# A gated delta-rule layer with experts: the chain of gates and decays in two halves of 16 tiles

## What was changed

The chain is made once for each half of 16 tiles. The first half's gates are scaled on VectorE between the third and the fourth group of eight tiles; its other steps stand after the fourth group. The second half's gates are scaled when the last gate products are there, and its other steps stand between the first chunks of the loop. The gate products of the second half go into another bank, as do its sums and rows; the rows of a half have a tile of their own. The copies of the upper modulation rows move ahead of the third group, together with a clearing of `dec3`. -exp(A_log) is made ahead of the first half's gates. All `idle_products` of the first stage go. GpSimd's scaling of rk by the decays waits for each half on its own.

```diff
...
@@ -339,6 +340,18 @@
         def v_bank(n):
             return bank[4 if n == NCH - 1 else 2 + n % 2]
 
+        def half_tiles(h):
+            return slice(h * (NT // 2), (h + 1) * (NT // 2))
+
+        def logit_bank(h):
+            return bank[2 + 4 * h]
+
+        def decay_sums(h, which):
+            return bank[5 - 2 * h][:, which * NT:which * NT + NT // 2]
+
+        def dec_rows(h):
+            return bank[7 - 5 * h][0:3 * Q, 0:P]
+
         def rkT_bank(g):
             return bank[RKT_BANKS[g % len(RKT_BANKS)]]
 
@@ -526,10 +539,10 @@
                 pool.tensor_tensor(x_all[:, ts, :], x_all[:, ts, :], wkbe_all[:, ts, :], ALU.add).then_inc(s_base1, 1)
 
 
-            pool.wait_ge(s_tok, 1)
             pool.wait_ge(s_rk, NG)
             pool.wait_ge(s_base1, NG)
             for n in range(NCH):
+                pool.wait_ge(s_tok, 1 + n // (NCH // 2))
                 ts = slice(2 * n, 2 * n + 2)
                 pool.tensor_tensor(rke_all[:, ts, :], rk_all[:, ts, :],
                                    e_dec[:, ts].unsqueeze(2).to_broadcast([P, B, D]), ALU.mult).then_inc(s_rke, 1)
@@ -660,7 +673,29 @@
 
             rstd1(0)
             rstd1(1)
+            def gate_exps(h):
+                hs = half_tiles(h)
+                act.wait_ge(s_gz, h + 1)
+                act.activation(tok[:, 9:11, hs], tok[:, 9:11, hs], ACT.Exp, scale=-1.0)
+                link(act.activation(g_t0[:, hs], g_t0[:, hs], ACT.Exp, scale=-1.0))
+                act.activation(g_t0[:, hs], g_t0[:, hs], ACT.Ln, bias=one_t[:]).then_inc(s_ge, 1)
+
+            def decay_exps(h):
+                hs = half_tiles(h)
+                act.wait_ge(s_dec, h + 1)
+                act.activation(e_dec[:, hs], dec[:, hs], ACT.Exp)
+                act.activation(gam[:, hs], dec_sum[:, hs], ACT.Exp)
+                act.activation(d_dec[:, hs], g_t1[:, hs], ACT.Exp).then_inc(s_dece, 1)
+
+            def dec_t_copy(h):
+                act.wait_ge(s_dtp, h + 1)
+                act.activation(dec_t[h][:], dec_rows(h), ACT.Copy).then_inc(s_dt, 1)
+
             for i in range(4):
+                if i == 3:
+                    act.wait_ge(s_w, 16 * N_SMALL)
+                    act.activation(neg_a[:], alog[:], ACT.Exp).then_inc(s_nega, 1)
+                    gate_exps(0)
                 squares(i)
                 if i >= 2:
                     rkT_copy(i - 1)
@@ -669,20 +704,9 @@
                     rstd1(i + 2)
                 if i == 0:
                     rkT_copy(i)
-            act.wait_ge(s_w, 16 * N_SMALL)
-            act.activation(neg_a[:], alog[:], ACT.Exp).then_inc(s_nega, 1)
-            act.wait_ge(s_const, N_CONST)
-
-            act.wait_ge(s_gz, 1)
-            act.activation(tok[:, 9:11, :], tok[:, 9:11, :], ACT.Exp, scale=-1.0)
-            link(act.activation(g_t0, g_t0, ACT.Exp, scale=-1.0))
-            act.activation(g_t0, g_t0, ACT.Ln, bias=one_t[:]).then_inc(s_ge, 1)
-            act.wait_ge(s_dec, 1)
-            act.activation(e_dec, dec, ACT.Exp)
-            act.activation(gam, dec_sum, ACT.Exp)
-            act.activation(d_dec, g_t1, ACT.Exp).then_inc(s_dece, 1)
-            act.wait_ge(s_dtp, 1)
-            act.activation(dec_t[:], bank[4][0:3 * Q, 0:P], ACT.Copy).then_inc(s_dt, 1)
+            decay_exps(0)
+            dec_t_copy(0)
+            gate_exps(1)
 
             for n in range(NCH):
                 q = n % 2
@@ -696,8 +720,12 @@
                     ins = act.activation(lexp[:, q, b, :], bank[4 + q][:, c0 + P:c0 + 2 * P], ACT.Exp,
                                          bias=dec[:, t:t + 1], scale=-1.0)
                 ins.then_inc(s_l, 1)
-
-            act.wait_ge(s_tok, 1)
+                if n == 2:
+                    decay_exps(1)
+                if n == 4:
+                    dec_t_copy(1)
+
+            act.wait_ge(s_tok, 2)
             for n in range(NCH):
                 q = n % 2
                 act.wait_ge(s_pa, n + 1)
@@ -922,9 +950,6 @@
             bounded(2).then_inc(s_ga, 1)
             ln1_stats(2)
             h_of(1)
-            ln1_stats(3)
-            h_of(2)
-            h_of(3)
             dve.wait_ge(s_mod, 2)
             for b in range(B):
                 hi = bank[5 + 2 * b]
@@ -932,12 +957,65 @@
                 dve.tensor_scalar(mods[:, 4, b, :], hi[:, P:2 * P], 1.0, None, ALU.add)
                 ins = dve.tensor_copy(mods[:, 5, b, :], hi[:, 2 * P:3 * P])
             rows_there = done(ins)
+            after(rows_there)
+            dve.memset(dec3[:], 0.0).then_inc(s_hi, 1)
+
+
+            def gate_logits(h):
+                hs = half_tiles(h)
+                dve.wait_ge(s_logit, (h + 1) * NG // 2)
+                link(dve.tensor_tensor(z3[:, :, hs], logit_bank(h)[:, 0:3 * NT // 2].rearrange("p (t k) -> p k t", k=3),
+                                       nrm[:, hs].unsqueeze(1).to_broadcast([P, 3, NT // 2]), ALU.mult))
+                link(dve.tensor_scalar(z_alpha[:, hs], z_alpha[:, hs], dtb[:], None, ALU.add))
+                dve.scalar_tensor_tensor(g_t0[:, hs], z_alpha[:, hs], -1.0, z_alpha[:, hs], ALU.mult,
+                                         ALU.max).then_inc(s_gz, 1)
+                link(dve.tensor_scalar(g_t1[:, hs], z_alpha[:, hs], 0.0, None, ALU.max))
+
+            def decays(h):
+                hs = half_tiles(h)
+                dve.wait_ge(s_ge, h + 1)
+                link(dve.tensor_tensor(g_t1[:, hs], g_t1[:, hs], g_t0[:, hs], ALU.add))
+                dve.tensor_scalar(decay[:, hs], g_t1[:, hs], neg_a[:], None, ALU.mult).then_inc(s_decay, 1)
+                link(dve.tensor_scalar(tok[:, 9:11, hs], tok[:, 9:11, hs], 1.0, None, ALU.add))
+                link(dve.reciprocal(tok[:, 0:2, hs], tok[:, 9:11, hs]))
+                dve.tensor_tensor(beta_n[:, hs], beta[:, hs], nrm[:, hs], ALU.mult)
+
+            def sums(h):
+                hs = half_tiles(h)
+                dve.wait_ge(s_decp, h + 1)
+                dve.tensor_copy(dec[:, hs], decay_sums(h, 0))
+                dve.tensor_scalar(neg_dec[:, hs], decay_sums(h, 0), -1.0, None, ALU.mult)
+                link(dve.tensor_copy(dec_sum[:, hs], decay_sums(h, 1)))
+                dve.tensor_tensor(g_t1[:, hs], dec_sum[:, hs], dec[:, hs], ALU.subtract).then_inc(s_dec, 1)
+
+            def split(h):
+                hs = half_tiles(h)
+                link(dve.tensor_copy(dec3[:, 0, hs], dec[:, hs]))
+                link(dve.tensor_tensor(dec_res[:, 0, hs], dec[:, hs], dec3[:, 0, hs], ALU.subtract))
+                link(dve.tensor_copy(dec3[:, 1, hs], dec_res[:, 0, hs]))
+                link(dve.tensor_tensor(dec_res[:, 1, hs], dec_res[:, 0, hs], dec3[:, 1, hs], ALU.subtract))
+                dve.tensor_copy(dec3[:, 2, hs], dec_res[:, 1, hs]).then_inc(s_dec3, 1)
+
+            def token_scalars(h):
+                hs = half_tiles(h)
+                dve.wait_ge(s_dece, h + 1)
+                dve.tensor_tensor(beta_e[:, hs], beta[:, hs], e_dec[:, hs], ALU.mult).then_inc(s_tok, 1)
+
+            ln1_stats(3)
+            h_of(2)
+            dve.wait_ge(s_nega, 1)
+            dve.tensor_scalar(neg_a[:], neg_a[:], -1.0, None, ALU.mult).then_inc(s_nega, 1)
+            dve.wait_ge(s_nega, 2)
+            gate_logits(0)
+            h_of(3)
+            decays(0)
             dve.wait_ge(s_ga, 1)
-            after(rows_there)
             link(bounded(5))
             dve.tensor_tensor(gb_diff[:], mods[:, 5, 1, :], mods[:, 5, 0, :], ALU.subtract)
             dve.wait_ge(s_w, 16 * N_SMALL)
             dve.wait_ge(s_const, N_CONST)
+            sums(0)
+            split(0)
 
             dve.tensor_tensor(w_out_ga[:], w_out_sb[:].unsqueeze(1).to_broadcast([P, B, D]), mods[:, 2, :, :],
                               ALU.mult)
@@ -952,37 +1030,8 @@
                 dve.wait_ge(s_rkT, g)
                 dve.tensor_copy(rkT_all[:, :, 1 + 2 * P * g:1 + 2 * P * (g + 1)],
                                 rkT_bank(g)[:].rearrange("p (b w) -> p b w", b=B)).then_inc(s_rkT, 1)
-            dve.wait_ge(s_nega, 1)
-            dve.tensor_scalar(neg_a[:], neg_a[:], -1.0, None, ALU.mult).then_inc(s_nega, 1)
-            dve.wait_ge(s_nega, 2)
-
-
...
-            dve.wait_ge(s_dece, 1)
-            dve.tensor_tensor(beta_e, beta, e_dec, ALU.mult).then_inc(s_tok, 1)
-
+            gate_logits(1)
+            token_scalars(0)
 
             for n in range(NCH):
                 q = n % 2
@@ -996,6 +1045,14 @@
                     ins = dve.scalar_tensor_tensor(m_all[:, t, :], gram[:, b, 0:P], beta[:, t:t + 1],
                                                    lexp[:, q, b, :], ALU.mult, ALU.mult)
                 ins.then_inc(s_m, 1)
+                if n == 0:
+                    decays(1)
+                if n == 1:
+                    sums(1)
+                if n == 2:
+                    split(1)
+                if n == 3:
+                    token_scalars(1)
 
 
             dve.wait_ge(s_m, NCH)
@@ -1384,44 +1441,52 @@
```

(49 more changed lines are left out.)

## The program it belongs to

```python
h = layernorm(x) * (1 + ca) + sa                      # x: 2 x 2048 tokens x 128; ca, sa, ga, ... from c
gate = sigmoid(h @ W_gate.T);  beta = sigmoid(h @ W_beta.T)
decay = -exp(A_log) * softplus(h @ W_alpha.T + dt_bias)
rk = h / norm(h);  wk = rk shifted by one token       # in chunks (64 tokens here, 128 in the kernel, with the same result)
dec = cumsum(decay, within a chunk)
L_mask = exp(where(lower, dec_i - dec_j, -inf))
M = strict_lower((wk * beta) @ wk.T * L_mask);  A = inverse(I + M)
v = A @ (h @ W_write.T * beta);  wk_cumdecay = A @ (wk * beta * exp(dec))
for each chunk:                                       # the state S runs through the chunks
    v_new = v - wk_cumdecay @ S
    o = (rk * exp(dec)) @ S + ((rk @ wk.T) * L_mask) @ v_new
    S = S * exp(dec_last) + (wk * exp(dec_last - dec)).T @ v_new
x = x + ga * (x_in + (o * gate) @ W_out.T)            # x_in: the h above
h = layernorm(x) * (1 + cb) + sb
x = x + gb * expert_ffn(h)                            # 8 experts, each token goes to the one of largest affinity
```

## The kernel as it stood

| | |
|---|---|
| median of three runs | 327.45 us (326.55 to 327.74) |
| the profiled execution | 327.68 us, span 325.5 us |
| busy: TensorE, VectorE, ScalarE, GpSimd | 79%, 76%, 64%, 48% of the span |
| the chain that ended last, by engine | TensorE 43%, VectorE 27%, ScalarE 14%, issue 7%, DMA 3% |
| granted TensorE clock, 40 to 48 us, 48 to 56, 56 to 64, 64 to 72, 72 to 80 | 0.50, 0.93, 0.50, 0.88, 1.00 |
| mean of one of the 32 normalisations (L886) | 599 ns |

### Its profile

How to read it: one execution, slowest core, us unless ns; L and a number is a source line. 1 busy time by engine, 2 the same in 40 slices (tenths; PEclk the granted TensorE clock), 3 DMA queues, 4 the chain that set the end, 5 groups by cost and what they waited for, 6 DMA issues and landing times.

```text
span 325.5 us, 8062 instructions
## 1 busy us (share of the span) xinstructions
PE 257.5 (79%) x2167; PEld 216.4 (66%) x2168; DVE 248.1 (76%) x979; ACT 209.4 (64%) x729; POOL 156.1 (48%) x234
## 2 busy tenths in 40 slices
PE   0868297599666768999999988476899999999960
PEld 0325276477555557899989888341499999989950
DVE  3899997468899962379999999966178777777860
ACT  2086674399799942558897686563477777677720
POOL 6065562487486010033476766787034444444450
PEclk9965659599999967999999999857899999999995
DMA  7720000000000250000012722143323233333200
GB/s 199 193 83 1 0 2 0 0 3 1 0 0 4 62 198 2 2 0 3 19 52 70 275 81 69 41 141 111 85 76 99 83 95 90 99 85 90 81 30 0
DMA packets 20211, 20.57 MB, mean 63 GB/s; under 512 B 7616, under 2 KB 18116, under 8 KB 19920
## 3 DMA queue, kind: packets, MB, share of 16 engines
q1 hardware_dynamic: 17392, 13.78, 15.3%
q0 software_dynamic: 2784, 6.37, 5.5%
HBM read 12.56 MB, written 8.01 MB: 63 GB/s over the span
## 4 chain that ended last, share of the span: by engine, by line
PE 43%; DVE 27%; ACT 14%; issue 7%; DMA 3%; POOL 1%; SPq 1%; ACTq 1%; DVEq 0%
PE bank L1648 11%; PE bank L1658 10%; DVE h_all L886 5%; PE bank L1430 2%; ACT kd_all L710 2%; ACT wkbe_all L708 2%; ACT vb_all L717 2%; DMA x_all<-x 2%; PE bank L1526 2%; PE bank L1365 2%; PE bank L1533 2%; DVE ring L1085 2%; DVE h_all L894 1%; DVE h_all L891 1%; DVE st L871 1%
## 5 line engine op out<-in xcount | busy, mean ns | idle before, releaser
L606 POOL DMA_INDIRECT out<-h_all,vb_all x39 | 38.2, 978 | 52.7 <-DVE h_all L1304 51.2
L1658 PE MATMUL bank<-m_all,h_all 128*128 x312 | 42.3, 278 | 2.6 <-ACT h_all L837 1.2
L1648 PE MATMUL bank<-vb_all,rk_all 128*128 128x128 f32 x312 | 43.3, 282 | 0.0
L1283 DVE TENSOR_SCALAR h_all<-bank,b_sb 128x128 f32<-128x128 f32 x78 | 23.9, 347 | 24.5 <-PE bank L1648 18.0
L1658 PEld LDWEIGHTS bank<-m_all,h_all 128*128 128x128 f32 x312 | 37.9, 191 | 4.7 <-issue 4.6
L1648 PEld LDWEIGHTS bank<-vb_all,rk_all 128*128 128x128 f32 x312 | 37.8, 191 | 0.1
L589 POOL DMA_INDIRECT bucket<-work,slot_i x32 | 32.0, 1001 | 8.0 <-issue 7.7
L1365 PE MATMUL bank<-ones_bf,ident_bf 128*128 128x512 bf16 x93 | 32.0, 493 | 4.6 <-DVE h_all L894 2.3
L580 POOL TENSOR_TENSOR ring<-ring,mods 128x256 f32<-128x256 f32 x16 | 11.6, 726 | 43.7 <-DVE ring L1085 43.7
L830 ACT ACTIVATE vb_all<-bank,ln_b_sb,ln_g_sb 128x128 f32<-128x128 f32 x39 | 17.9, 459 | 20.5 <-PE bank L1640 18.1
L826 ACT ACTIVATE rk_all<-rkT_all 128x512 f32 x39 | 24.5, 633 | 6.7 <-issue 6.3
(11 more groups left out here) (253 smaller groups left out, 821.2 us busy)
## 6 DMA issues: line engine op xcount, KB each, us to landing
vb_all<-bucket SPq DMA_DIRECT2D x39, 130.0 KB, 2.1
x_all<-x SPq DMA_DIRECT2D x8, 256.0 KB, 5.4
rkT_all<-w_t SPq DMA_DIRECT2D x1, 2048.0 KB, 7.6
m_all<-w_t SPq DMA_DIRECT2D x1, 2048.0 KB, 8.5
bucket<-blank SPq DMA_DIRECT2D x1, 1040.0 KB, 5.7
out<-h_all,vb_all POOLq DMA_INDIRECT x39, 2.3
bucket<-work,slot_i POOLq DMA_INDIRECT x32, 2.8
h_all<-b SPq DMA_DIRECT2D x1, 512.0 KB, 4.3
```

What stands on the lines that cost most here:

```text
L606: pool.indirect_dma_start(out=out_rows, out_offset=bass.IndirectOffsetOnAxis(ap=tile_rows[u][:, COL_ID:COL_ID + 1].bitcast(U32), axis=0), ...
L1283: ins = dve.tensor_scalar(hidT[u % 2][:, c * P:(c + 1) * P], bank[2 + u % 2][:, c * P:(c + 1) * P], b1_sb[:, c:][:, bass.ds(e // P, 1)], 0 ...
L1648: ins = pe.matmul(bank[2 + 2 * half + u % 2][:, at * P:(at + 1) * P], w1_tile[:, u % 4, c * P:(c + 1) * P], zT[u % 2], start=True, stop=True)
L1658: ins = pe.matmul(bank[6 + u % 2][:, 0:D], hidT[u % 2][:, c * P:(c + 1) * P], w2_rows[:, c * D:][:, bass.ds(e, D)], start=(c == 0), stop=( ...
```

## Expected

VectorE's four groups of eight normalised tiles, then the chain of gates and decays, were taken as the bounds where the change acts. The sum was 327.45 + 0.5 + 2.5, about 330.5 us, range 326.8 to 333.5 us.

## Timing with the edit

The kernel with the change takes 333.18 us in the median (330.99 to 337.65 us, 4 runs), and the kernel before, run beside it, 327.06 us (326.55 to 327.74). The change makes the kernel slower, by 5.3 us by the ratio and by 6.1 us by the medians. The profiled execution took 333.29 us, with a span of 331.1 us against 325.5.

The account below looks back on a forecast made before the run.

Parts of the forecast that it names:

- The chain that goes: Between last gate products and chunk loop: 5.7 us uncovered, an estimated 1.2 us remaining, worth 4.5 us.
- VectorE's standstill: Ahead of the fourth group: VectorE waits some 6 us, normalisations take 2.1 us instead of 6.2, group ends about 4 us late.
- VectorE's queue behind the fourth group: First half's steps ahead of the last transposes' copies add up to 1 us; loop starts 0 to 1 us later.
- The clock: At the last gate products: without idle products they may stay at half clock, adding about 1 us at most.
- The loop: In the chunk loop: second half adds about 1 us to ScalarE, 3 us to VectorE, partly in gaps; counted 2.5 us.
- way to the other side: Fourth group and later VectorE steps regain standstill, second half hides in loop gaps: about 325.5 us; over 0.5% faster given 0.17.

## Looking back

### Why the prediction had the direction right and the size too small

The prediction was 330.5 us with a range up to 333.5; measured were 333.18 us against 327.06. It forecast 3 us of loss, and there were 5.3 us by the ratio and 6.1 by the medians. The main cause is where the split put its parts: VectorE stood still for 6.30 us ahead of the fourth group of tiles, and TensorE ran the second half's products in the middle of the loop, whose first eight chunks took 14.50 us instead of 10.32.

- **The chain that goes.** The prediction had 5.7 us between the last gate products and the loop, of which all but 1.2 us would go. From the gate products' end to the loop's first product it was 5.8 us, and is 0.9. This step held.
- **VectorE's standstill.** It said that the first half's scaling, put ahead of the fourth group of tiles, would make VectorE wait some 6 us for the gate products of tile 15 and for -exp(A_log), and that the group's normalisations would then take 2.1 us instead of 6.2 because GpSimd is through. The wait is 6.30 us, the normalisations take 2.14, and the group ends 3.3 us late, where 4 were forecast. With the scaling behind the fourth group alone, the kernel took 329.46 us, 3.7 less than with the change; in the traces 2.6 us of that are the earlier start of the loop and 1.25 us a shorter loop. This step held, and it is one of the two main causes.
- **VectorE's queue behind the fourth group.** "Up to 1 us" was too small: it grew by 2.4 us, although 1.4 us of copies had moved out of it. The first half's steps were priced by their own length, but two of them, on 16 columns, took 1.26 and 1.30 us while GpSimd worked, and further ones wait 0.52 us for the sums. So the loop started 2.1 us later, where 0 to 1 us were forecast.
- **The clock.** "About 1 us at most" for the lost idle products was mis-sized. The last sixteen gate products alone took 3.57 us instead of 2.15. In the kernel before, the loss of the idle products by itself cost 2.2 us (329.51 against 327.28). Six such products in a gap of TensorE took 2.6 us off a kernel with the two main causes mended (325.67 instead of 328.29), though the one execution of it that was traced gained nothing.
- **The loop.** This is the step that failed most. The prediction took ScalarE for the engine that limits the loop, added up the second half's work on ScalarE and VectorE, let part of it fall into gaps, and came to 2.5 us. TensorE's part and the clock in the loop it put at nothing. The loop's first eight chunks took 4.2 us more. Of these, 2.3 us are TensorE's: it runs the second half's sums and rows in the middle of its own order (1.0 us), waits there for steps that VectorE has only just reached (0.9 us, and 0.4 us that the trace does not divide), and the chunk's decay rows stand behind. The other 1.9 us are the clock: it was 0.50 until 76 us, where TensorE and not ScalarE set the pace, with 1.71 us for a chunk. With the same steps one or two chunks further back the clock rose at 68 to 70 us instead of 76 to 78, chunks 0 to 8 took 10.81 us, and the kernel 330.73 us.

So the measured loss has two main causes, each shown by an edit that takes it away: the standstill of VectorE (3.7 us in the median when taken away alone) and the place of the second half's products in TensorE's order (2.4 us alone, where the intervals overlap and the trace shows 3.7 us of the loop). Both mended, the kernel took 328.29 us, 4.9 us less than with the change and not 6.1, so they overlap in part. The missing idle products are the third, of like size to the second; their price inside the changed kernel was not measured by itself, as the run that put all of them back also held up the sums (334.38 us). That the measured time still lay under the range's upper end was luck: no term of the forecast stood for TensorE's products in the loop or for the loop's clock.

The forecast's way to the other side was that the fourth group would win back the standstill and the second half would hide in the gaps, for 325.5 us. Neither happened by itself. With the scaling behind the fourth group, the steps further back and six idle products in a gap, the kernel came to 325.67 us against 327.14 of the kernel before, a ratio of 0.9961 (0.9935 to 0.9987). So the shorter chain is probably worth something here. Six products more at such a place in the kernel before were not tried, so a part of this gain may be theirs.

### What to carry to other kernels

When a chain is split and one part is moved into an earlier stage, ask of each engine that works in order what its next instruction will wait for at the new place, and how long before that the wait's source was queued: a step is hidden only if it is queued well ahead of its use on every engine, and if the engine that runs it is not the one that sets the pace there. Price small instructions by what runs beside them, not by their own length. And work that nobody reads may be holding a clock: whoever removes it should look at the granted clock of the stretch behind it, and whoever puts it back should look at what stands in the queue behind it.

### What the runs showed of the hardware

A VectorE operation on 128 x 16 numbers can take as long as a GpSimd operation beside it. GpSimd's timeline in the changed kernel:

```profile
48.37 1.67 POOL L537 TENSOR_TENSOR wkbe_all<-h_all,mods 128x512 f32<-128x512 f32 x1 [6.29 <-DVE h_all L922]
...
50.12 1.26 POOL L539 TENSOR_TENSOR x_all<-x_all,wkbe_all 128x512 f32<-128x512 f32 x1
```

GpSimd's first operation ends at 50.04 us and its second at 51.38; VectorE's two small ones, which started at 48.81 and 50.11 us and took 1.26 and 1.30, end at 50.07 and 51.41. Where GpSimd is idle, steps of the chain on 16 columns take 0.17 to 0.23 us. The Trainium skill, "SBUF — State Buffer", section "SBUF: two separate sides", says that GpSimd and those operations of VectorE that need it (two inputs in SBUF, or a mode with two ports) share a pair of ports under an exclusive lock, held for a whole instruction, so that the other blocks. The trace agrees: the ends fall together within 0.03 us, and the eight normalisations, 2.14 us alone, took 6.22 beside GpSimd.

The granted clock did not last where the idle products were simply put back into the changed kernel at their old places. It was 0.93 from 60 to 64 us, where TensorE waited 2.66 us for VectorE's copies, and 0.50 from 64 to 68 us, where it ran the gate products behind them. The Trainium skill, "TensorE: Matmul & The Clock Gate", Part 1, says that the array is throttled by default and that activity releases it, between the two levels of 1.2 and 2.4 GHz. The gate products agree with two levels: 3.57 us at 0.50 in the changed kernel, and 2.15 us in the kernel before, where the stretch from 48 to 56 us had 0.93. In the traced execution of the kernel that had the standstill taken away, the steps further back and six idle products in a gap, TensorE was busy in all of 52 to 60 us, with gate products, sums, transposes and those six, and was granted 0.50 throughout.
